# Two graph attention blocks: weight splits after the heads, and scores of the second block from x(Wa)

### What does this kernel compute?

```python
def gat_layer(x, W, a_src, a_dst, b, heads, d):
    h = (x @ W).reshape(N, heads, d)
    as_n = einsum('nhd,hd->nh', h, a_src)
    ad_n = einsum('nhd,hd->nh', h, a_dst)
    e = leaky_relu(as_n[src] + ad_n[dst], 0.2)
    ex = exp(e - segment_max(e, dst)[dst])
    z = segment_sum(ex, dst)
    return segment_sum(h[src] * (ex / z[dst]), dst) + b
...
for block in (0, 1):
    y = gat_layer(x, W1, a1_src, a1_dst, b1, heads, d)     # heads concatenated
    y = gat_layer(elu(y), W2, a2_src, a2_dst, b2, 1, 768)
    x = layernorm(x + y)
```

### What does the change do?

Of the 104 pieces to be split, the 16 of the first block's W2 stay before the heads, and none lies beside the heads. Of the second block's W1, 12 pieces (two heads) are split after the weights of the first block's one-head layer and before its outputs are evacuated, 12 between its output tiles, and the 32 of the last W2 after the ELU of each chunk in the second block, three by three. ScalarE makes the high half in one instruction from the unscaled piece, and VectorE the low half; GpSimd subtracts only for the first W1. SyncE now issues loads and stores of the pieces after the 16.

For each piece of the second block's W1, VectorE also reduces it against `a_src` and `a_dst`: this gives W a, 768 x 2 for each head. TensorE then gets the scores of two heads at a time as x (W a), with 18 small matmuls of four columns for each tile of x: for the first two heads as soon as a tile of the first block's output is turned, for the other two after each tile of features. The reductions of L1388 stay in the one-head layers alone. The scores of the first two heads become rows after the first tile of features, and VectorE spreads its low halves of features between the maxima. In the first head of the second block, the sum of weights (chunk -1) and the first chunk of outputs now run tile by tile together.

```diff
-        N_EARLY = 30
-        N_LATE = len(JOBS) - N_EARLY
-        EARLY = [range(N_EARLY * t // T, N_EARLY * (t + 1) // T) for t in range(T)]
-        LATE = [range(N_EARLY + N_LATE * g // HA, N_EARLY + N_LATE * (g + 1) // HA) for g in range(HA)]
+        N_W1B = N_W2A + HB * KF
+        N_PAIR = N_W2A + HB // 2 * KF
+        EARLY = [range(N_W2A * t // T, N_W2A * (t + 1) // T) for t in range(T)]
+        FIRST_PAIR = range(N_W2A, N_PAIR)
+        NEXT_PAIR = [range(N_PAIR + min(12, 3 * (t // 2)), N_PAIR + min(12, 3 * (t // 2) + 3)) if t % 2 == 0 else range(0)
+                     for t in range(T)]
+        BY_CHUNK = [range(min(len(JOBS), N_W1B + 3 * i), min(len(JOBS), N_W1B + 3 * i + 3)) for i in range(KB)]
...
+            def job_io(jobs):
+
+                for m in jobs:
+                    rows, w, _, to = JOBS[m]
+                    sp.wait_ge(w_lo, NW0 + m + 1)
+                    sp.dma_start(to, wsp(m)[0:rows, :, 0:w]).then_inc(job_stored[m % 2], 16)
+                    if m < N_W1B - 1 and (m - N_W2A) % KF == KF - 1:
+                        load_arow1((m - N_W2A) // KF + 1)
+                    if m + 2 < len(JOBS):
+                        load_job(m + 2)
...
+            def pair_scores(i, t, out):
+
+                if t == 0:
+                    pe.wait_ge(v1_ready, i + 1)
+                terms = [(j, lx, lv) for j in range(KF) for lx, lv in ((0, 0), (0, 1), (1, 0))]
+                for j, lx, lv in terms:
+                    last = nc.tensor.matmul(out, xt[:, t % 2, lx, j, :], v1[:, j, lv, i, :],
+                                            start=(j, lx, lv) == terms[0], stop=(j, lx, lv) == terms[-1])
+                last.then_inc(al1_done, 1)
...
             def turn_y(d):
                 turn_x(T + d, ytile[0:P, d % 2, :], lambda: pe.wait_ge(y_done, d + 1))
+                if d >= 1:
+                    pair_scores(0, d - 1, PS[0:P, 7, 300:304])
...
             for t in range(T):
                 head_features(0, t)
-            head_scores(0)
-            for t in range(3):
-                head_features(1, t)
+                if t == 0:
+                    pe.wait_ge(al1_used, T)
+                    turn_scores(G1, 2, 2)
+                if t >= 2:
+                    pe.wait_ge(al1_used, T + t - 1)
+                pair_scores(1, t, PS[0:P, t % 2, 0:4])
+            head_features(1, 0)
+            pe.wait_ge(al1_used, 2 * T)
             pe.wait_ge(alt_used, 2)
...
-            turn_m(G1)
-            pe.wait_ge(mt_used, rows(G1))
-            for t in range(3, T + 5):
+            turn_scores(G1 + 2, 2, 2)
+            turn_m(G1, 3)
+            for t in range(1, T + 5):
                 if t < T:
                     head_features(1, t)
                 if t >= 5:
+                    if t == 5:
+                        pe.wait_ge(alt_used, 3)
+                        pe.wait_ge(mt_used, rows(G1))
                     chunk(0, -1, t - 5)
-            head_scores(1)
+                    chunk(0, 0, t - 5)
...
             for g in range(HA + 1):
-                if g < HA:
-                    split_jobs(LATE[g])
...
                 weights_of(g)
+                if g == G0:
+                    split_jobs(FIRST_PAIR)
...
+            def split_jobs(jobs):
+                for m in jobs:
+                    n = NW0 + m
+                    rows, w, _, _ = JOBS[m]
+                    view = stage[0:rows, n % 2, 0:w]
+                    if N_W2A <= m < N_W1B:
+                        k, j = (m - N_W2A) // KF, (m - N_W2A) % KF
+                        dve.wait_ge(arow1_in, 32 * (k + 1))
+                        piece_in(dve, m)
+                        for a in range(2):
+                            q = 2 * (m - N_W2A) + a
+                            if q >= 2:
+                                dve.wait_ge(v_sum, q - 1)
+                            nc.vector.tensor_tensor_reduce(out=junk_v[:, a], in0=view, in1=arow1[:, a, :], scale=W_SCALE,
+                                                           scalar=0.0, op0=ALU.mult, op1=ALU.add,
+                                                           accum_out=v1_f[:, k, a, j:j + 1]).then_inc(v_sum, 1)
+                    dve.wait_ge(w_hi, n + 1)
+                    nc.vector.scalar_tensor_tensor(out=wsp(m)[0:rows, 1, 0:w], in0=view, scalar=W_SCALE,
+                                                   in1=wsp(m)[0:rows, 0, 0:w], op0=ALU.mult,
+                                                   op1=ALU.subtract).then_inc(w_lo, 1)
...
                 weights_of(g)
+                if g == G0:
+                    split_jobs(FIRST_PAIR)
                 n0 = 0 if g == G0 else T
...
             def head_low(k, t):
                 n = D2 + k * T + t
                 acc = PS[0:P, 6 + t % 2, 0:CB]
-                if t == 0:
-                    dve.wait_ge(arow_in, 64 + 32 * (k + 1))
...
-                scores(n, G1 + k, t, junk_head, acc, arow1)
...
                 elu_low(n, 128, 0)
                 dve.wait_ge(ul_done, n + 1)
-
-            for t in range(T):
+                split_jobs(BY_CHUNK[n - HA])
+
+            for t in range(3):
                 head_low(0, t)
-            for t in range(2):
-                head_low(1, t)
-            maxima(G1)
-            weights_of(G1, lambda t: head_low(1, t + 2) if t + 2 < T else None)
+            maxima(G1, lambda t: head_low(0, 3 + t // 2) if t % 2 == 0 else None)
+            head_low(0, 8)
+            head_low(0, 9)
+            head_low(1, 0)
+            weights_of(G1, lambda t: head_low(1, t + 1) if t + 1 < T else None)
```

More of the change, by code:

```diff
@@ L193, in gnn_kernel @@
         w_scaled = sem("w_scaled")
+        v_sum = sem("v_sum")
+        v1_ready = sem("v1_ready")
+        al1_done = sem("al1_done")
+        al1_used = sem("al1_used")
         w_hi = sem("w_hi")
@@ L196, in gnn_kernel @@
         ws_stored = [sem(f"ws_stored{i}") for i in range(2)]
+        job_in = [sem(f"job_in{i}") for i in range(2)]
+        job_stored = [sem(f"job_stored{i}") for i in range(2)]
         w2_in = sem("w2_in")
@@ L267, in gnn_kernel, with piece_in, halves_free, stored @@
                  for k in range(KB) for i in range(2)]
-        N_EARLY = 30
-        N_LATE = len(JOBS) - N_EARLY
-        EARLY = [range(N_EARLY * t // T, N_EARLY * (t + 1) // T) for t in range(T)]
-        LATE = [range(N_EARLY + N_LATE * g // HA, N_EARLY + N_LATE * (g + 1) // HA) for g in range(HA)]
+        N_W1B = N_W2A + HB * KF
[5 more added lines that the diff above has]
+        BY_CHUNK = [range(min(len(JOBS), N_W1B + 3 * i), min(len(JOBS), N_W1B + 3 * i + 3)) for i in range(KB)]
         halves_early = hl_out[:, :, 0:1024].rearrange("p s (l n) -> p s l n", l=2)
-        halves_late = xt[:, :, :, :, :].rearrange("p a l k n -> p (a l k n)")[:, 0:2048].rearrange(
-            "p (s l n) -> p s l n", s=2, l=2)
+        halves_late = arow1[:, :, :].rearrange("p a n -> p (a n)").bitcast(F16).rearrange("p (s l n) -> p s l n", s=2, l=2)
         def wsp(m):
-            return (halves_early if m < N_EARLY else halves_late)[:, m % 2]
+            return (halves_early if m < N_W1B else halves_late)[:, m % 2]
+        def piece_in(eng, m):
+            if m < N_W2A:
+                eng.wait_ge(w_in[m % 2], 16 * ((NW0 + m) // 2 + 1))
+            else:
+                eng.wait_ge(job_in[m % 2], 16 * ((m - N_W2A) // 2 + 1))
+        def halves_free(eng, m):
+            if m >= N_W2A + 2:
+                eng.wait_ge(job_stored[m % 2], 16 * ((m - N_W2A) // 2))
+            elif m >= 2:
+                eng.wait_ge(ws_stored[m % 2], 16 * (m // 2))
+        def stored(eng, m):
+            for i in range(2):
+                eng.wait_ge(ws_stored[i], 8 * N_W2A)
+                if m > N_W2A:
+                    eng.wait_ge(job_stored[i], 16 * ((m - N_W2A + 1 - i) // 2))
         LAG = 3
@@ L343, in low_piece, with split_io @@
                 pool.wait_ge(w_hi, n + 1)
[L344 to L347, removed]
-                    rows, w, _, to = JOBS[m]
[L349 to L353, removed]
+                hi, lo = [w1a[:, n // 2, l, n % 2 * FH:(n % 2 + 1) * FH] for l in range(2)]
+                nc.gpsimd.tensor_tensor(lo, stage[:, n % 2, 0:FH], hi, ALU.subtract).then_inc(w_lo, 1)
+                load_piece(n + 2)
+            def split_io(jobs):
+                for m in jobs:
+                    n = NW0 + m
+                    rows, w, _, to = JOBS[m]
                     pool.wait_ge(w_lo, n + 1)
                     pool.dma_start(to, wsp(m)[0:rows, :, 0:w]).then_inc(ws_stored[m % 2], 16)
[L356 to L361, removed]
+                    if m + 2 < N_W2A:
+                        load_piece(n + 2)
             def load_w1b(k):
@@ L404, in _ @@
             arows(1, arow, as2_0.rearrange("h c -> (h c)"), ad2_0.rearrange("h c -> (h c)"), (arow_used, 1))
[L405 to L408, removed]
+            stored(pool, N_W2A)
             for i in range(2):
@@ L517, in store_turned, with load_job, load_arow1 @@
```

(113 more changed lines are left out.)

100 lines of the change are left out of this document (48 added, 52 removed).

### What does the profiler show before the change?

The page is one execution under the profiler, slowest core; times in us unless marked ns, Lnnn a source line. Parts: engine busy times, 40 slices in busy tenths (PEclk is TensorE's granted clock), DMA queues, the critical chain, the costliest instruction groups (busy, mean ns, idle before and its releaser), DMA issues.

```text
span 1908.0 us, 20513 instructions
## 1 busy us (share of the span) xinstructions
PE 1429.9 (75%) x7193; PEld 959.6 (50%) x7193; DVE 1262.3 (66%) x1864; ACT 610.0 (32%) x781; POOL 267.2 (14%) x382
## 2 busy tenths in 40 slices
PE   6898804544566556977879369989989696999597
PEld 3666602222333324866755235545545254888486
DVE  7788739999899864269554595685784921113784
ACT  3345513444345343015011142442442521000420
POOL 7133421223211230000001010010000000000000
PEclk9999957776777677988989788999999698999799
DMA  3123333223222133111443221423422348111032
GB/s 88 39 60 89 102 86 94 90 91 100 69 75 62 55 105 68 41 50 34 120 145 103 74 93 26 80 80 71 77 59 55 88 37 149 65 65 44 1 85 86
DMA packets 86283, 142.99 MB, mean 75 GB/s; under 512 B 62626, under 2 KB 62938, under 8 KB 83484
## 3 DMA queue, kind: packets, MB, share of 16 engines
q0 software_dynamic: 21040, 93.42, 17.0%
q1 hardware_dynamic: 65160, 48.45, 11.7%
HBM read 101.12 MB, written 40.72 MB: 74 GB/s over the span
## 4 chain that ended last, share of the span: by engine, by line
PE 48%; DVE 29%; issue 7%; DMA 6%; ACT 6%; DVEq 1%; POOL 1%; ACTq 0%; POOLq 0%
PE PS L596 12%; PE PS L778 10%; DVE ring L1253 9%; PE PS L851 8%; PE PS L599 6%; PE PS L696 6%; DVE ring L1300 4%; DVE ring L1315 4%; DVE areg L1315 3%; PE PS L637 2%; DMA h1s<-hl_out 2%; DVE hl_out L1388 2%; DVE areg L1322 2%; ACT areg L996 1%; PE PS L721 1%
## 5 line engine op out<-in xcount | busy, mean ns | idle before, releaser
L696 PE MATMUL PS<-areg,hreg 125*128 125x375 f32 (+1 forms) x480 | 213.8, 599 | 76.0 <-DVE areg L1315 76.0
L851 PE MATMUL PS<-areg,hreg 125*128 125x375 f16 (+1 forms) x1440 | 261.9, 342 | 2.7 <-DVE ring L1343 2.7
L988 ACT ACTIVATE ring<-ring,al_low 125x1250 f32<-125x1250 f32 x140 | 186.9, 1335 | 183.0 <-DVE ring L1300 181.8
L1300 DVE SCALAR_TENSOR_TENSOR ring<-p_b,al_rest 125x1250 f32<-125x1250 f32 x140 | 212.0, 1522 | 40.1 <-DMA p_b<-p_rows 23.5
L778 PE MATMUL PS<-hreg,areg 125*125 125x385 f16 (+1 forms) x1200 | 207.2, 334 | 23.6 <-DVE areg L1322 23.6
L851 PEld LDWEIGHTS PS<-areg,hreg 125*128 125x128 f16 x1440 | 141.0, 98 | 117.8 <-DVE ring L1343 3.1
L778 PEld LDWEIGHTS PS<-hreg,areg 125*125 125x125 f16 x1200 | 166.4, 139 | 62.6 <-issue 19.1
L696 PEld LDWEIGHTS PS<-areg,hreg 125*128 125x128 f32 x480 | 100.6, 219 | 170.5 <-issue 100.4
L1253 DVE CUSTOM_DVE_ANT_0 ring<-wbuf,nomask 125x1250 bf16<-125x1250 f32 x80 | 139.3, 1803 | 25.9 <-DMA wbuf<-as_rows 25.7
L596 PE MATMUL PS<-areg,ring 128*125 128x384 f16 (+1 forms) x680 | 145.5, 334 | 9.2 <-DMA ring<-h1s 8.0
L1402 DVE SCALAR_TENSOR_TENSOR hreg<-PS,hreg 125x768 f16<-125x768 f32 x20 | 19.2, 958 | 183.8 <-ACT hreg L1091 183.8
(11 more groups left out here) (186 smaller groups left out, 2256.9 us busy)
## 6 DMA issues: line engine op xcount, KB each, us to landing
xt<-x1t POOLq DMA_DIRECT2D x40, 375.0 KB, 3.3
p_b<-p_rows SPq DMA_DIRECT2D x12, 1220.7 KB
h1s<-hl_out SPq DMA_DIRECT2D x32, 312.5 KB, 8.9
ring<-h1s POOLq DMA_DIRECT2D x9, 1000.0 KB, 5.1
stage<-in_L_gnn_W POOLq DMA_DIRECT2D x44, 192.0 KB, 2.9
stage<-in_L_gnn_W POOLq DMA_DIRECT2D x24, 256.0 KB, 4.2
w2b_s<-xt POOLq DMA_DIRECT2D x32, 192.0 KB, 2.4
wbuf<-as_rows SPq DMA_DIRECT2D x8, 610.4 KB
```

What stands on the lines that cost most here:

```text
L696: last = nc.tensor.matmul(PS[:, bank + q, 0:w], h0[0:P, t, g, :], a32[0:P, t, c:c + w], start=t == 0, stop=t == T - 1)
L851: last = nc.tensor.matmul(PS[:, bank + q, 0:w], lhs, ahl[0:P, l, t, c:c + w], start=t == 0 and i == 0, stop=t == T - 1 and i == len(terms) ...
L988: nc.scalar.activation(ring[0:P, j % 2, :], ring[0:P, j % 2, :], ACT.Exp, bias=al_low[0:P, g % 2, t:t + 1]).then_inc(exp_done, 1)
L1300: nc.vector.scalar_tensor_tensor(out=ring[0:P, j % 2, :], in0=p_b[0:P, 0, :], scalar=al_rest[0:P, g % 2, t:t + 1], in1=p_b[0:P, 1, :], op0 ...
```

### How fast was the old version?

| what | value |
|---|---|
| median of 3 runs | 1916.59 us (1914.18 to 1922.19) |
| span of the profiled execution | 1908.0 us |
| TensorE matmul busy | 1429.9 us, 75% |
| VectorE busy | 1262.3 us, 66% |
| ScalarE busy | 610.0 us, 32% |
| GpSimd busy | 267.2 us, 14% |

### What was expected?

The prediction took VectorE to set the pace in the first block's eight heads. It summed 96 us gained against 61 lost, 35 us less, cut to 29 for split delays: 1888 us, between 1850 and 1918.

### Did it help?

Slower: a run takes 4.5% more time than it did.

The changed kernel takes 1999.11 us (median of 4 runs, 1996.47 to 2003.19) against 1915.38 us for the kernel before beside it: a ratio of 1.0454, 95% interval 1.0414 to 1.0494. It is slower. The profiled execution has a span of 2001.4 us, 93.4 us more than before.

The account below looks back on a forecast made before the run.

Parts of the forecast that it names:

- Heads of the first block faster by 28 us: First block's eight heads, paced by VectorE: without GpSimd's subtractions, 80 maxima each save 0.35 us, 28 us in all.
- by 15 us, for the last head without weight loads: First block's last head: the chain no longer runs through weight loads of 6.25 and 2.84 us with splits; 15 us gained.
- Fewer pieces before the heads, 16 instead of 30, 8 us less: Before the first block's heads: fourteen fewer pieces to split may give 8 us.
- a dozen pieces before the first evacuation, 36 us: First block's output layer: twelve pieces at 3 us each make TensorE wait some 36 us for a free bank.
- ten score passes of 18 small matmuls, 25 us: First block's output layer: ten passes at 2.5 us, from a weight load of 139 ns, cost 25 us.
- Second block 30 us faster at its start and 15 later: Second block: score reductions leave VectorE's feature loop; 30 us gained at its start, streamed first chunk included, 15 us later.
- cut by 6 for delays of the remaining splits: Whole kernel: the summed gain of 35 us was lowered to 29 for delays of the remaining splits.
- The strongest way to the other side, 1930 us: Inserted and per-chunk splits wait fully for loads, first dozen costs 60 us, maxima no faster: 1930 us; slower overall had 0.15.

### Why was the prediction wrong?

The forecast was 1888 us, 29 us faster; the kernel became 84 us slower (1999.11 against 1915.38). The main cause is that the splits of the weights were put into the program order of VectorE and ScalarE at three places where each of them waits for something late, and everything behind them on these engines waited too. Three edits that move the same work, and take none away (the low halves ahead of the heads one tile later, a dozen pieces of the second block's W1 beside features instead of ahead of an evacuation, two pieces per chunk instead of three), brought the kernel from 1989.56 to 1855.63 us, which is 0.972 of the time before the change.

- **Heads of the first block faster by 28 us, for VectorE's maxima without GpSimd's subtractions beside them, and by 15 us, for the last head without weight loads: right, the second term too large.** They took 444.6 us instead of 483.9, so 39.3 us less. The first mechanism holds: the maxima fell from 1803 to 1457 ns, which is 28 us for 80, and with nothing but idle subtractions given back to GpSimd they rose to a mean of 1761 ns and the heads to 479.0 us. The second term was no run of its own. From the last head's first maximum to its ELU the traces show 131.8 us before and 118.4 after; 4.6 us of that are its ten maxima, so some 9 us are left for it. The Trainium skill, "SBUF — State Buffer", section "SBUF: two separate sides", says that VectorE with two inputs in SBUF and GpSimd reading SBUF take one shared port pair in turn. The trace agrees roughly: a maximum started every 2.17 us beside GpSimd and every 1.38 us without, and a GpSimd subtraction of this shape took 0.95 us elsewhere in the same run, which would make 2.33 us in strict turn.

- **Fewer pieces before the heads, 16 instead of 30, 8 us less: wrong.** The stretch grew by 33.9 us. The step that failed: fewer pieces were counted as less work, but their low halves moved from GpSimd, which could wait beside the others, into VectorE's order. There each waits for ScalarE's high half, which follows the tile's product on TensorE, which follows VectorE's own one-hot rows; so VectorE stood still for 74.4 us and started each next tile late. One tile later in the order, the same low halves had 0.15 us of idle time in front of them where 7.41 us stood, and the first maximum came at 253.6 us instead of 299.2, which is 11.7 us earlier than before the change: the forecast gain stood behind the wait.

- **In the first block's one-head layer: a dozen pieces before the first evacuation, 36 us; ten score passes of 18 small matmuls, 25 us: near in sum (58.0 us for 61), by luck, since the second term was wrong.** TensorE waited 38.9 us for its bank, as forecast; 7.80 us of VectorE's time in the dozen went to a wait that the forecast did not name, for `a_src` and `a_dst` of the next head to be loaded over the last. A score pass was put at 2.5 us, from the mean busy time of a weight load, 139 ns. Where TensorE ran on, at a granted clock of 1.00, it added 1.05 us: its output tiles then started every 11.57 us instead of 10.52 (the last two lines are of before), so 58 ns for each of 18 matmuls. The ten passes together were busy for 15.3 us. The busy time of an instruction that overlaps its neighbours is not its pitch. What filled the gap is in part the next dozen of pieces, between the tiles: TensorE waited 13.28 us for the turned tiles once, where it was 5.02 us. No run took these pieces away. Split beside the features instead, the first dozen cost nothing to be seen: the part up to the first evacuation fell from 188.3 to 148.6 us, below the 151.9 of before.

```profile
1013.67 10.08 PE L842 MATMUL PS<-hreg,areg 125*125 125x385 f16 x60
...
1024.23 1.15 PE L652 MATMUL PS<-v,xt 128*125 128x4 f16 x18
1025.24 10.08 PE L842 MATMUL PS<-hreg,areg 125*125 125x385 f16 x60
...
953.30 10.04 PE L778 MATMUL PS<-hreg,areg 125*125 125x385 f16 x60
...
963.82 10.04 PE L778 MATMUL PS<-hreg,areg 125*125 125x385 f16 x60
```

- **Second block 30 us faster at its start and 15 later, cut by 6 for delays of the remaining splits: wrong, and the largest miss.** From its first features to its last chunk it lost 41.1 us (-12.4 and +53.5). Only the start came as forecast in kind, 12.4 us. The step that failed is the 6 us: the prediction did not go through one chunk. There are two staging buffers, so the first two pieces after an ELU are there, and the third is loaded only once the first is done. Its load goes through SyncE's queue behind the stores of the ELU's output; ScalarE waited for it for 7.4 to 12.9 us at each of ten chunks, 99.9 us in all, and VectorE waited with it before it evacuated the next chunk: the second and third evacuations came 18.2 and 22.6 us after the ones ahead of them, where it was 10.9 and 16.0 us. TensorE's wait for the next head's weights went from 29.0 to 81.3 us. With two pieces per chunk the stretch from the first weights to the last chunk took 489.0 us, 25.8 less than before the change, of which 15 were lost again in the last layer. So the third piece had eaten a gain, but a smaller one than forecast: with all three edits the second block took 885.3 us from its first features to the end, 13.7 less than before, against 39 in the forecast.

- **The strongest way to the other side, 1930 us, by splits that wait for their loads in full: in part the way it went.** It asked for 5 us a piece in the first dozen, for splits per chunk that wait for their loads, and for maxima no faster. The dozen took 41.3 us (889.5 to 930.7 us), 3.4 us a piece, and the maxima did become faster. The splits per chunk did wait for their loads; that is the step that cost most, and this way had no price of its own for it.

Left open: why the loads of the 192 KB pieces are slow. No run put them on another queue. The 256 KB pieces landed in 4.1 us from SyncE's queue and in 4.2 us from GpSimd's, which speaks for what runs beside them (the many small packets of the stores, or the broadcast of the next head's row) and against the queue as such. The Trainium skill, "DMA: Bandwidth & Descriptors", section "Two DMAs through the same engine are not ordered", says that descriptors of one queue of a DMA engine start in order; a load behind two stores would then wait for them to start. No run here shows whether they did. What the runs show is that the length of a load alone does not set the cost: with two pieces per chunk the loads landed later still, in 6.8 us, and the kernel was 55 to 64 us faster. Also open is what the splits between the output tiles, left as they were, cost in sum, and how the second block's gain is shared between the scores from x (W a) and the streamed first chunk.

### What carries over to other kernels?

Work that is moved to an engine with spare time can cost far more by what it waits for than by its duration (here 8.4 us of low halves stood behind 74.4 us of waiting): for each place in the order ask what its last input is and who stands behind it. Walk one period of a loop with its buffers (here two buffers and three pieces meant one full load per period) before putting a small number on a delay. When a change removes contention and adds waits, the stretches of the trace tell the two apart, and moving the waiting piece by one iteration shows what is left.

### What did the runs show of the hardware?

- VectorE's maxima over two inputs in SBUF took 1.45 us alone and 2.23 us beside GpSimd subtractions, which themselves took 2.09 us there and 0.95 us elsewhere in that run: both engines lost.
- 18 matmuls with four columns each and a weight load of 128 x 125 each took 1.05 us of TensorE's time at a granted clock of 1.00, 58 ns apiece, though their weight loads show a mean of 157 ns in the trace.
- A piece of 192 KB landed in 2.9 us from GpSimd's queue and in 5.4 us from SyncE's, where stores and a broadcast load share the queue with it; a piece of 256 KB, loaded in another part of the kernel, in 4.2 and 4.1 us.
- SyncE took 0.36 to 0.39 us to issue most stores of the ELU's output, and 4.0 to 6.7 us for the one soon after the broadcast load of the next head's row, before the change and after.
